# Group sums one third of the expert pieces later, unread matmuls ahead of the gate, and the second row of a direction behind one piece

## The edit

Four edits, all in TensorE's program.

- In a slot that holds group sums of the next image, they stand behind the second third of the side work, and no longer behind the first. Image 0 has a loop of its own and keeps its order.
- Ten unread matmuls (512 columns, bf16) stand ahead of the mean of the second half in slot 15, written to bank PH.
- Sixteen unread matmuls stand ahead of the first half of the gate scores in slot 16, written to bank PO. Both are also in the tail.
- In the last slot of a direction, the second half row of the next direction stands behind the first piece of the last third, and no longer behind all of it. In slot 15 there are no pieces, and the order stays as it was.

```diff
--- before.py
+++ after.py
@@ -220,7 +220,7 @@
                 227, 229, 231, 233, 234, 236, 238, 240, 242, 246, 250, 250, 250, 250, 250)
         SSM_PLACES = ((0, slice(0, L), (PH, NH)), (1, slice(0, L), (PY, NH)), (2, slice(0, HALF), (PO,)),
                       (2, slice(HALF, L), None))
-        PACE_FIRST, PACE_SECOND = 28, 14
+        PACE_FIRST, PACE_SECOND, PACE_MEAN, PACE_GATE = 28, 14, 10, 16
         E_B = NE * NH
         DRAIN = (CT - 1,) + tuple(range(CT - 1))
         PAIRS_B = E_B * PAIRS
@@ -1266,10 +1266,10 @@
                 pe.wait_ge(ln_sq, c * NH + (s + 1))
                 over_channels(PH, sq, s).then_inc(ln_var, 1)
 
-            def keep_pace(count):
+            def keep_pace(count, bank=PO):
 
                 for _ in range(count):
-                    pe.matmul(banks(PO), one_row(0), bcs[:, 0, 0:HALF], start=True, stop=True)
+                    pe.matmul(banks(bank), one_row(0), bcs[:, 0, 0:HALF], start=True, stop=True)
 
             def sum_mean(b):
 
@@ -1490,8 +1490,11 @@
                     if 1 <= i <= TT:
                         turn(b, i - 1)
                     if m == T_GATE:
+                        keep_pace(PACE_MEAN, PH)
                         pe.wait_ge(x1_attn, b * TT + TT)
                         norm_mean(PY, x1, 1)
+                    if m == T_GATE + 1:
+                        keep_pace(PACE_GATE)
                 if part == 1:
                     if m == 1:
                         for s in range(NH):
@@ -1577,10 +1580,10 @@
                     gate_row(b * E_B + ec, ec // NH, ec % NH)
                 expert_second(b * E_B + ec, p, o)
 
-            def expert_pieces(b, m, part):
+            def expert_pieces(b, m, part, chosen=slice(None)):
 
                 at = steps_at(b + 1, m)
-                for c in pieces(m, part) if m >= T_PAIR else ():
+                for c in pieces(m, part)[chosen] if m >= T_PAIR else ():
                     q, r = c // PIECES, c % PIECES
                     if r < CT:
                         second_layer(b, q - 2, r)
@@ -1609,18 +1612,25 @@
                 if k == 0:
                     next_step(b, k, n, 0)
                 third(b - 1, m, 0)
-                if n < N - 1:
+                if n < N - 1 and sums_at(b, k, n) is None:
                     between(b, k, n)
                 third(b - 1, m, 1)
+                if sums_at(b, k, n) is not None:
+                    between(b, k, n)
                 if n < N - 1:
                     b_half(b, k, n + 1, 1)
                 elif after:
                     b_half(*after, 0, 0)
-                third(b - 1, m, 2)
+                if n == N - 1 and after:
+                    if m < SIDE:
+                        side(b - 1, m, 2)
+                    expert_pieces(b - 1, m, 2, slice(0, 1))
+                    b_half(*after, 0, 1)
+                    expert_pieces(b - 1, m, 2, slice(1, None))
+                else:
+                    third(b - 1, m, 2)
                 if k == 0:
                     steps_read(b, k, n)
-                if n == N - 1 and after:
-                    b_half(*after, 0, 1)
 
             def beside(b):
```

## The program it belongs to

```python
# x: (4, 384, 32, 32) float32
# layer 0: group norm, then a selective scan in four directions (16 states each), layer norm, gelu
x = x + _L0_conv_ref(_gn(x), ...)
def step(h, inp):                      # per direction k, channel d, state n, over 1024 places
    dtt, ut, bt, ct = inp
    h = h * exp(dtt[..., None] * A) + (dtt * ut)[..., None] * bt[:, :, None, :]
    y = einsum('bkdn,bkn->bkd', h, ct)
# layer 1 on tokens: causal attention, then four experts (384 -> 1536 -> 384), top 2 of the gate
t = _to_tokens(x)
t = t + _L1_attn_ref(_ln_t(t), Wq, Wk, Wv)
t = t + _L1_ffn_ref(_ln_t(t), gate_w, gate_b, w1, b1, w2, b2)
x = _from_tokens(t, x)
def _gn(v, G=32, eps=1e-5):            # mean and variance over groups of 12 channels and all places
    ...
```

## Baseline

| | |
|---|---|
| median of 3 runs | 4246.68 us (4246.04 to 4249.31) |
| the profiled execution | 4248.31 us, span 4246.2 us |
| TensorE (PE) matmul busy | 3489.2 us, 82% |
| VectorE (DVE) busy | 3222.3 us, 76% |
| GpSimd (POOL) busy | 3025.6 us, 71% |
| ScalarE (ACT) busy | 2017.0 us, 48% |
| mean granted TensorE clock | 0.903 |
| chain that ended last | PE 36%, DVE 29%, ACT 17%, issue 9%, POOL 8% |

### Its profile

How to read it: one execution, slowest core, us unless ns; L and a number is a source line. 1 busy time by engine, 2 the same in 40 slices (tenths; PEclk the granted TensorE clock), 3 DMA queues, 4 the chain that set the end, 5 groups by cost and what they waited for, 6 DMA issues and landing times.

```text
span 4246.2 us, 27496 instructions
## 1 busy us (share of the span) xinstructions
PE 3489.2 (82%) x9408; PEld 1626.6 (38%) x9408; DVE 3222.3 (76%) x2098; ACT 2017.0 (48%) x2105; POOL 3025.6 (71%) x1422
## 2 busy tenths in 40 slices
PE   5666666577998999587998997788999996899999
PEld 2222222245344334254343342363333332644443
DVE  5999899989888888989888889898888895100000
ACT  2434344354665657455755565455656553211111
POOL 3888788789888889798988898798899893000000
PEclk8777778788999999788999998898999998999999
DMA  2111111111232223112332232112222231012222
GB/s 80 56 45 45 44 45 65 51 36 57 100 98 97 97 94 107 61 40 70 106 108 83 99 117 84 41 63 84 95 99 95 99 107 36 23 52 75 76 77 69
DMA packets 79411, 316.26 MB, mean 74 GB/s; under 512 B 9244, under 2 KB 16284, under 8 KB 79272
## 3 DMA queue, kind: packets, MB, share of 16 engines
q1 hardware_dynamic: 79272, 314.51, 22.0%
HBM read 306.55 MB, written 7.93 MB: 74 GB/s over the span
## 4 chain that ended last, share of the span: by engine, by line
PE 36%; DVE 29%; ACT 17%; issue 9%; POOL 8%; DMA 0%; SPq 0%; DVEq 0%; POOLq 0%; ACTq 0%
DVE h L1022 18%; PE ps L1540 12%; PE ps L1561 10%; ACT ps L656 6%; DVE dbu L1007 5%; POOL h L515 5%; POOL acc L536 3%; ACT L656 3%; ACT hid L797 2%; PE ps L1258 2%; PE ps L1405 2%; PE ps L1437 2%; ACT L797 2%; PE ps L1458 2%; ACT L646 1%
## 5 line engine op out<-in xcount | busy, mean ns | idle before, releaser
L1022 DVE TENSOR_TENSOR_SCAN h<-ps,dbu 128x1024 f32<-128x1024 f32 x768 | 1756.1, 2287 | 201.7 <-ACT ps L656 153.1
L515 POOL TENSOR_TENSOR h<-h,cbc 128x1024 f32<-128x1024 f32 (+1 forms) x768 | 1523.6, 1989 | 427.1 <-DVE h L1022 425.4
L656 ACT ACTIVATE ps<-dt,ch 128x1024 f32<-128x1024 f32 x768 | 858.7, 1118 | 1426.8 <-DVE h L1022 1424.9
L536 POOL TENSOR_TENSOR acc<-acc,h 128x1024 f32<-128x1024 f32 x602 | 1426.5, 2383 | 92.0 <-DVE h L1034 59.9
L1561 PE MATMUL ps<-hid,ring 128*128 128x512 f32 x2304 | 1077.8, 608 | 2.2 <-DVE x L1165 2.2
L1540 PE MATMUL ps<-xln,ring 128*128 128x512 f32 x2304 | 1044.0, 597 | 27.2 <-ACT dt L646 19.6
L1007 DVE TENSOR_TENSOR dbu<-dtu,ps 128x1536 f32<-128x1536 f32 (+2 forms) x576 | 897.5, 1558 | 109.4 <-PE ps L1370 107.5
L1561 PEld LDWEIGHTS ps<-hid,ring 128*128 128x128 f32 x2304 | 447.1, 195 | 534.9 <-issue 496.3
L1540 PEld LDWEIGHTS ps<-xln,ring 128*128 128x128 f32 x2304 | 438.2, 191 | 549.5 <-issue 513.7
L1370 PE MATMUL ps<-bcs,sel 128*128 128x512 bf16 (+2 forms) x576 | 224.2, 389 | 299.4 <-DVE dbu L1007 187.6
L797 ACT ACTIVATE hid<-ps,b_sb 128x512 f32<-128x512 f32 x384 | 254.1, 686 | 442.9 <-PE ps L1540 441.1
(11 more groups left out here) (138 smaller groups left out, 2186.7 us busy)
## 6 DMA issues: line engine op xcount, KB each, us to landing
ring<-in_wpk SPq DMA_DIRECT2D x192, 768.0 KB, 4.3
cbc<-c_rows SPq DMA_DIRECT2D x256, 512.0 KB, 3.7
spare<-in_x SPq DMA_DIRECT2D x7, 1536.0 KB, 8.1
out<-x SPq DMA_DIRECT2D x4, 1536.0 KB, 6.8
ring<-qk_rows SPq DMA_DIRECT2D x4, 576.0 KB, 5.9
ring<-in_wqkv SPq DMA_DIRECT2D x4, 576.0 KB, 7.0
tmp<-in_gmat SPq DMA_DIRECT2D x4, 448.0 KB, 3.5
u<-in_x SPq DMA_DIRECT2D x1, 1536.0 KB, 7.9
```

Source lines behind the costliest of these rows:

```text
L515: pool.tensor_tensor(h[:, j, first:], h[:, j, first:], cbc[:, n % 2, first:], ALU.mult).then_inc(hc_done, 1)
L536: pool.tensor_tensor(acc[:, j, :], so_far[:, j, :], h[:, j, :], ALU.add).then_inc(acc_done, count)
L656: act.activation(banks(DA, 2), dt[:, k % 2, j, :], ACT.Exp, scale=nega[:, j, n + k * N:n + k * N + 1]).then_inc(da_done, 1)
L1022: dve.tensor_tensor_scan(rev(h[:, j, :], k), rev(banks(DA, 2), k), rev(dbu[:, n % 2, j, :], k), 0.0, ALU.mult, ALU.add).then_inc(scan_done, 1)
```

## Timing with the edit

New time over old: 0.9944, so faster.

| | before | changed |
|---|---|---|
| median | 4246.4 us (4245.67 to 4249.31, 6 runs) | 4222.14 us (4220.86 to 4227.85, 6 runs) |
| the profiled execution | 4248.31 us, span 4246.2 us | 4221.95 us, span 4220.1 us |
| mean granted clock | 0.903 | 0.913 |

The changed kernel is 24.3 us faster: the ratio is 0.9944, 95% interval 0.9931 to 0.9957.

A forecast was written before the change was run, and what follows sets the result against it. It took TensorE and VectorE to take turns where the change acts, with no work removed. Terms of 7, 8, 6 and 3.5 us gave 24.5 us at best; 0.6 of it, 15 us, gave 4232 us, range 4220 to 4244.

The forecast's parts named there:

- The rival is TensorE's clock: Whole kernel, posed for the experiments: TensorE's clock, lifted by the unread matmuls, is the main cause; no chance given.
- 1 us for each of eight direction ends: Direction ends: VectorE waits 2.35 us behind three pieces; with one ahead TensorE stalls about as long, leaving 8 us.
- Group sums, 7 us forecast: Group sums: the second third fills TensorE's idle time; of VectorE's 1.31 and 3.33 us, 3.5 us per image stay, twice.
- The give-back: Group sums: ScalarE gets the second sums later and gives back about 1.2 us, an estimate.
- Unread matmuls beside the scan, 6 us forecast: Gate stages beside the scan: ten save VectorE's 1.47 us wait for a mean, the gate about 0.5 us, three times.
- The gate was booked at 0.5 us: Gate beside the scan: a saving of about 0.5 us, three times, within the 6 us.
- Unread matmuls in the tail, 3.5 us forecast: Tail: gate scores fall from 10.12 to about 5 us, less 1.5 us for the ten that delay the mean.
- The factor of 0.6 on the sum: All terms: part is absorbed where the other engine soon ends the wait, so 0.6 of 24.5 us counts, 15 us.
- The unreduced sum: All terms together before the factor: 24.5 us at best.
- The strongest way to slower: Direction ends: TensorE paces both engines, eight 2.3 us stalls are lost, 4256 us; slower by over 0.2% had 0.06.

## Looking back

### Why the prediction was right, and where its terms were wrong

The forecast was 4232 us, faster, with a range of 4220 to 4244. The kernel took 4222.14 us: the direction and the range held, at the range's lower edge. That the total came inside is partly luck, as its terms missed in both directions.

**The main cause.** More than half of the gain comes from the second half row of the next direction, which TensorE used to broadcast behind three expert pieces and now broadcasts behind one. VectorE's wait for it fell from 2.35 us to 0.48 (image 1) and 0.70 us (images 2 and 3) at the end of direction 1, and from 4.40 to 0.48 us at the end of direction 2. Over three images the stretches around these ends brought 14.5 us of a span that is 26.1 us shorter. With this edit alone the steps at those ends were 14.4 us and the kernel was 11.9 us faster than before; with this edit undone and the other two kept, they were 0.5 us and the kernel was 18.0 us slower than the changed one, each taken against the kernel before that was measured beside it. The rival is TensorE's clock, lifted by the 26 unread matmuls: alone they brought 15.3 us, more than the half row alone. But only 7.4 of the 17.3 us by which the profiled span was shorter lay in their own slots, taking them out of the changed kernel cost 10.8 us against 18.0, and the two kernels with the half row and no unread matmuls gained 11.9 and 13.5 us at a mean clock of 0.902 to 0.906, no higher than before (0.902 to 0.908).

**The step that failed most: 1 us for each of eight direction ends, 8 us.** Two things were wrong. The wait was taken from one end, the smallest; at the end of direction 2 it was 4.40 us. And TensorE's own stall was booked as a cost. In image 1 it was 2.36 us at the one end and 0.20 us at the other, and was not paid: a stall of 1.85 us that TensorE had had a half row later was gone for it. In images 2 and 3 it was 3.12 us at the end of direction 1; the granted clock over the 6.4 us behind was 0.79 and VectorE waited 1.51 us for the half row after, yet the whole stretch came out as far ahead as in image 1. Measured were 1.3 us for each of three ends, 3.5 us for each of three, and 0.3 us for each of the last two, 15.1 us in all.

**Group sums, 7 us forecast, 4.0 us measured.** The waits of 1.31 and 3.33 us went, as said. The give-back was put on ScalarE, at 1.2 us. It was GpSimd's: a three-element operation of VectorE took 2.02 instead of 0.61 us and ended with GpSimd's sum as before, and later scans waited 0.59 and 1.26 us for GpSimd. Nor is all of the 4.0 us this edit's: with the half row's place alone changed, these slots gained 3.3 us in the same two images, since the wait of 3.33 us was down to 1.61 us there. With the group sums' place alone changed the kernel took 4243.33 us, 3.3 us below the kernel before, with an interval that reaches to no change.

**Unread matmuls beside the scan, 6 us forecast, 7.7 us measured.** The 1.47 us ahead of the mean's reader went as forecast. The gate was booked at 0.5 us and gave about 1.1 us (7.7 us over three images, less 1.47 for each); 24 matmuls of the gate scores took 2.74 instead of 5.12 us there.

**Unread matmuls in the tail, 3.5 us forecast, 0.2 us measured.** The gate scores were to fall from 10.12 to about 5 us. They took 8.11 us: the granted clock was 0.96 for the first half and 0.50 for the second, though TensorE issued them without a gap, behind 0.98 us of idle time. The ten unread matmuls ahead of the mean cost 1.25 us, close to the 1.5 us forecast.

**The factor of 0.6 on the sum.** The unreduced sum was 24.5 us, and the medians differ by 24.3 us. That is no proof of the terms: 7.1 us too little at the direction ends and 1.7 us at the gates met 3.0 us too much at the group sums and 3.3 us in the tail. The factor stood for waits taken over by another engine. That happened at the group sums, but not at the direction ends, so as one factor on the whole it moved the likeliest time 10 us away from the measured one. That the unreduced sum met the measured one is luck.

**The strongest way to slower** was that TensorE sets the pace at the direction ends and its stalls are lost. At the stalls that the change makes, 0.20 to 3.12 us, the stretches gained all the same. At longer ones it does hold: with the half row ahead of all pieces TensorE stalled 5.20 us at an end, ran at a granted clock of 0.55 behind it, and the kernel took 4238.27 us, 16.1 us more than the changed one.

**What stays open.** The unread matmuls alone made the kernel 15.3 us faster, with only 7.4 us in the slots that hold them. The rest came from stretches that were not edited; at one of them, a direction end, the spell at the lower clock was shorter and eight matmuls took 5.22 instead of 6.46 us. In the changed kernel taking them out costs 10.8 us, and with the group sums moved but the half row left behind all pieces most of the far gains are gone. So the three parts don't add up (11.9, 3.3 and 15.3 us alone, 24.3 together), and what moves those spells was not isolated. The changed half row and the unread matmuls were not run together with the group sums in their old place, so what the group sums add there isn't known. Image 0, which nobody edited, differs by up to 2.5 us between kernels. And one of eleven runs of the kernel with the half row put back took 4230.41 us, the other ten 4238.68 to 4241.62: a difference of 8 us can arise with no edit at all. These bound how finely any of this can be read.

### What to carry to other kernels

Where two engines hand a small buffer back and forth, look at every place of the pattern before pricing it: here one end waited 2.35 us and its sister 4.40 us. Put ahead of the hand-over just as much other work as fits into the partner's own time: three pieces held VectorE up, none made TensorE stall 5.20 us and lose its clock, and one piece did best, though TensorE still stalled 2.36 or 3.12 us at one of the two ends. When a wait is taken off, look at once for the third engine that ends at the same moment as before; its end is the new bound.

### What the runs showed of the hardware that was not expected

- The granted clock fell in the middle of 48 matmuls issued without a gap, of four columns each and behind 0.98 us of idle time: 24 in 2.79 us at 0.96, the next 24 in 5.32 us at 0.50. Why it fell was not isolated.
- A stall of 2.36 us left the clock at full for the work behind it; one of 3.12 us was followed by 6.4 us at a mean of 0.79, one of 5.20 us by 6.6 us at a mean of 0.55. But the length alone does not decide: behind the same stall of 2.10 us twelve matmuls took 5.31 us in the kernel before and 6.95 us, the first 3.4 us at 0.50, with the half row's place alone changed.
- A VectorE operation of three elements took 0.61 us in one kernel and 2.02 us in the other, ending both times within 0.02 us of the end of GpSimd's sum.
- An edit at one place moved spells at the lower clock in stretches hundreds of microseconds away. Of the 17.3 us by which the span was shorter with the unread matmuls alone, 7.4 us lay in their own slots.
